# Weights split one stage early, and the last batch's turn ahead of its product, in a transformer block on one Trainium2 core

**Trace summary.** The page is one execution under the profiler, slowest core; times in us unless marked ns, Lnnn a source line. Parts: engine busy times, 40 slices in busy tenths (PEclk is TensorE's granted clock), DMA queues, the critical chain, the costliest instruction groups (busy, mean ns, idle before and its releaser), DMA issues. The chain is left out here.

```text
span 1491.8 us, 30487 instructions
## 1 busy us (share of the span) xinstructions
PE 1394.7 (93%) x12018; PEld 1181.3 (79%) x12018; DVE 930.8 (62%) x1745; ACT 867.9 (58%) x2421; POOL 361.5 (24%) x532
## 2 busy tenths in 40 slices
PE   6999999989999999999999998997899999998797
PEld 5787878767888888888888877997777777776687
DVE  3647473767766876777678764544566666676442
ACT  3646373756555565666566654443677767776454
POOL 1010010131211221112112200001565756564000
PEclk9999999999999999999999998998999999999899
DMA  9000000012000000000000002000100000000000
GB/s 253 13 1 1 1 2 1 2 32 98 9 9 9 9 9 9 9 11 14 2 14 11 2 1 86 1 0 13 30 18 9 17 17 18 17 10 2 1 25 25
DMA packets 25068, 30.27 MB, mean 20 GB/s; under 512 B 1408, under 2 KB 22880, under 8 KB 24672
## 3 DMA queue, kind: packets, MB, share of 16 engines
q1 hardware_dynamic: 24928, 28.33, 6.6%
HBM read 26.49 MB, written 1.84 MB: 19 GB/s over the span
## 5 line engine op out<-in xcount | busy, mean ns | idle before, releaser
L866 ACT ACTIVATE B_probs<-banks,B_neg_max 112x375 f32<-112x375 f32 x256 | 143.3, 573 | 110.6 <-DVE B_neg_max L986 110.6
L1802 DVE TENSOR_REDUCE D_neg_max<-banks 112x2 f32<-112x750 f32 x128 | 114.1, 934 | 84.4 <-PE banks L1936 84.4
L1706 ACT ACTIVATE D_probs<-banks,D_neg_max 112x375 f32<-112x375 f32 x256 | 143.2, 574 | 39.3 <-DVE D_neg_max L1802 39.3
L802 POOL TENSOR_TENSOR B_q_hi<-B_q_group,ones 128x224 fp32r<-128x224 f32 x64 | 38.0, 594 | 403.1 <-PE banks L1104 351.1
L986 DVE TENSOR_REDUCE B_neg_max<-banks 112x2 f32<-112x750 f32 x128 | 114.1, 933 | 25.1 <-PE banks L1104 23.7
L659 PE MATMUL banks<-B_ctxT,B_wk_hi 128*128 128x378 f32 x384 | 114.8, 353 | 3.8 <-DVE B_ctxT L711 2.2
L994 DVE TENSOR_SCALAR B_probs<-B_probs,B_rsums 112x375 f32<-112x375 f32 x256 | 104.5, 450 | 4.5
L1943 PE MATMUL banks<-ident,D_probs 112*126 112x112 f32 x768 | 97.0, 262 | 10.0 <-DVE D_probsT L1807 6.4
L659 PE MATMUL banks<-B_wv_hi,B_ctxT 128*126 128x512 f32 x288 | 105.9, 422 | 0.0
L1003 DVE TENSOR_TENSOR B_k_lo<-banks,B_k_hi 128x378 fp32r<-128x378 f32 x128 | 69.8, 548 | 53.4 <-ACT B_k_hi L880 53.4
L1127 PE MATMUL banks<-ident,B_probs 112*126 112x112 f32 x768 | 95.6, 260 | 6.6 <-DVE B_probs L994 5.3
(11 more groups left out here) (299 smaller groups left out, 3823.2 us busy)
## 6 DMA issues: line engine op xcount, KB each, us to landing
ctx<-in_ctx_dram SPq DMA_DIRECT2D x32, 189.0 KB
ctx<-in_ctx_dram SPq DMA_DIRECT2D x32, 92.2 KB
w_stage<-in_L_xattn_Wq_dram SPq DMA_DIRECT2D x2, 1024.0 KB, 8.1
w_stage<-in_L_xattn_Wp_dram SPq DMA_DIRECT2D x1, 2048.0 KB, 8.0
w_stage<-in_L_xattn_W_dram SPq DMA_DIRECT2D x2, 1024.0 KB, 6.3
out_dram<-x_tokens SPq DMA_DIRECT2D x4, 448.0 KB, 3.2
x_tokens<-in_x_dram SPq DMA_DIRECT2D x1, 1344.0 KB, 18.7
w_stage<-in_L_xattn_Wk_dram SPq DMA_DIRECT2D x1, 1024.0 KB, 9.5
```

What stands on the lines that cost most here:

```text
L866: nc.scalar.activation(P[:, c, 0:S], SB[0:N, c, 0:S], ACT.Exp, bias=nm[:, c:c + 1], accum_out=sm[:, c:c + 1]).then_inc(exp_done, 1)
L1706: nc.scalar.activation(P[:, m % 2, j, 0:S], SB[0:N, j, 0:S], ACT.Exp, bias=nm[:, m % 2, j:j + 1], accum_out=sm[:, odd, 4 * m + j:4 * m + j ...
L1802: nc.vector.tensor_reduce(nm[:, m % 2, 2 * half:2 * half + 2], SB[0:N, 2 * half:2 * half + 2, 0:S], AX.X, ALU.max, negate=True).then_inc(m ...
```

**Starting point.**

| | us |
|---|---|
| median of 3 runs | 1498.04 |
| lowest and highest of them | 1495.55, 2686.52 |
| the profiled execution's own time | 1493.63 |
| its span | 1491.8 |
| PE busy | 1394.7 (93%) |
| DVE busy | 930.8 (62%) |
| ACT busy | 867.9 (58%) |
| POOL busy | 361.5 (24%) |

**Task.**

```python
x = attn(ln(x,g1,b1), ln(x,g1,b1), Wq1, Wk1, Wv1, Wo1, bo1) + x   # 16 heads of 64
x = attn(ln(x,g2,b2), ctx, Wq2, Wk2, Wv2, Wo2, bo2) + x           # 16 heads of 64
h = ln(x,g3,b3) @ Wp + bp;  a, gate = split(h)                    # 256 -> 2 x 1024
x = a * gelu(gate) @ Wf + bf + x

q, k, v = x @ Wq + bq, ctx @ Wk + bk, ctx @ Wv + bv               # 16 heads of 16
out = softmax(q k' / 4) v @ Wo + bo
out = out + gelu(ln(out) @ W1 + b1) @ W2 + b2                     # 256 -> 1024 -> 256
x = x + out
```

**Change tried.** Five things are changed; what is computed stays the same.

1. The first half of the columns of C's Wp is split in B's last group: four ACT copies of 128 x 512 in the steps of its first batch, four DVE subtractions in the steps (13, 2), (13, 3), (14, 0) and (14, 1). They go into the tile of B's query weights, which are no longer needed there (`k.shared_w`). The other half follows in C's first two column blocks (`rest_weights`: ACT and DVE, one piece of 128 x 1024 each). Wf stays at C's start.
2. D's weights are split, and its first context turned and split, in the last group of C (class `NarrowStart`: `pe_turn`, `act_step`, `dve_step`); POOL zeroes at C's start; SP loads D's second context from there.
3. In D POOL's six copies of the value bias stand behind the first queries' split, and PE's wait for them moves from ahead of the first scores to the third step of the first two batches.
4. In D's last batch `second_turn` stands ahead of `product` on PE, and `pt_evac` ahead of the keys and of the output on DVE.
5. W1 is split and W2 rounded in D's last group (ACT in its second and third batch, POOL in its fourth); E itself makes only W2's remainder, on DVE.

```diff
+class NarrowStart:
...
+    def pe_turn(self, pe, banks):
+        k = self.k
+        pe.wait_ge(k.first_ctx_in[1], Context.LOADS)
+        for s in range(NS):
+            at = slice(ST * s, ST * (s + 1))
+            self.nc.tensor.transpose(banks[0][:, at], k.ctx_raw[:, s, 0:128], k.ident[0:ST, 0:ST])
+            ins = self.nc.tensor.transpose(banks[1][:, at], k.ctx_raw[:, s, C - 128:C], k.ident[0:ST, 0:ST])
+        ins.then_inc(self.turned, 1)
...
+    def act_step(self, act, j, banks):
+        nc, T = self.nc, self.T
+        if j == 2:
+            act.wait_ge(self.turned, 1)
+            nc.scalar.activation(T[:, 0, 0, :], banks[0][:, 0:SP], ACT.Copy).then_inc(self.c_hi, 1)
+            nc.scalar.activation(T[CR:128, 0, 2, :], banks[1][CR:128, 0:SP], ACT.Copy).then_inc(self.c_hi, 1)
+        if j == 3:
...
+            nc.scalar.activation(self.wkh[:, :, :], self.raw["k"], ACT.Copy).then_inc(self.w_hi, 1)
...
+        if j in (3, 6):
+            for s in range(2):
+                nc.scalar.activation(self.slots(self.wqh, j // 6, s), self.raw_slots(j // 6, s), ACT.Copy).then_inc(self.w_hi, 1)
+        if j == 6:
...
+            nc.scalar.activation(self.wvh[:, :, :], self.raw["v"], ACT.Copy).then_inc(self.w_hi, 1)
...
 def cross_attention(nc, k, a, nxt):
...
+                        if last and b == 0:
+                            to, at = next_columns(m)
...
+                            nc.scalar.activation(wqh[:, :, to], wp_raw[:, :, at], ACT.Copy).then_inc(wp_hi, 1)
...
                         pt_evac(i)
+                        if last and 6 <= i % (GB * MT) < 10:
+                            n = i % (GB * MT) - 6
+                            to, at = next_columns(n)
+                            dve.wait_ge(wp_hi, n + 1)
+                            nc.vector.tensor_tensor(wql[:, :, to], wp_raw[:, :, at], f32(wqh[:, :, to]), ALU.subtract
+                                                    ).then_inc(wp_lo, 1)
...
-            act.wait_ge(k.w_in[wp_name], 16)
-            for i, c in enumerate(parts):
-                nc.scalar.activation(wph[:, :, c], wp_raw[:, :, c], ACT.Copy).then_inc(w_hi, 1)
...
+            def rest_weights(half):
+                to, at = rest_columns(half)
+                nc.scalar.activation(rest_hi[:, :, to], wp_raw[:, :, at], ACT.Copy).then_inc(w_hi, 1)
...
                     elif g < NG - 1:
                         hidden(g + 1, 0)
+                    if g == 0 and j < 2 and gated:
+                        rest_weights(j)
+                    if gated and g == NG - 1:
+                        start.act_step(act, j, TB)
...
-            pe.wait_ge(w_lo, len(parts) // 2)
             product(0, 0)
...
-            pool.wait_ge(bv_in, 16)
-            for odd in range(2):
+
+            def value_biases(odd):
+                pool.wait_ge(bv_in, 16)
                 for s in range(NS):
                     nc.gpsimd.tensor_copy(v[:, odd, s, :, 1, :], bv[:, :, :]).then_inc(bv_set, 1)
...
                 queries_split(0, 0, 0, m)
+            value_biases(0)
+            value_biases(1)
...
+                        if g == NG - 1 and b == 3:
+                            c = slice(256 * m, 256 * (m + 1))
+                            pool.wait_ge(w1_hi, m + 1)
+                            nc.gpsimd.tensor_tensor(w1l[:, :, c], w1_raw[:, :, c], f32(w1h[:, :, c]), ALU.subtract
...
+                        if g == NG - 1 and b == 1:
...
+                            nc.scalar.activation(w1h[:, :, c], w1_raw[:, :, c], ACT.Copy).then_inc(w1_hi, 1)
+                        if g == NG - 1 and b == 2:
...
+                            nc.scalar.activation(w2h[:, c, :], w2_raw[:, c, :], ACT.Copy).then_inc(w2_hi, 1)
...
-                        if b != 3 and i:
+                        if (b != 3 or t == B - 1) and i:
                             pt_evac(i, (m - 1) % 2)
...
-            pe.wait_ge(bv_set, 2 * NS)
...
+                            if t < 2:
+                                pe.wait_ge(bv_set, NS * (t + 1))
...
-                        if b == 3:
+                        if b == 3 and t < B - 1:
                             product(g, b, t, m, odd)
                             second_turn(g, b, t, m)
...
-                        if b != 3:
+                        if b != 3 or t == B - 1:
                             second_turn(g, b, t, m)
                             product(g, b, t, m, odd)
```

236 lines of the change are left out of this document (146 added, 90 removed).

**Estimate beforehand.** TensorE (PE), busy 93% of the span, was taken as the bound. Removed 13.2 us, added costs making -8.0, and clock -1.6 gave -9.6 on 1493.6: 1484.0, plus 2 for the profiled execution's low time: 1486, range 1476 to 1498.

**Outcome.** Run time went down by 0.81%.

The changed kernel takes 1484.61 us in the median of five runs (1481.53 to 1485.40), against 1495.55 for the kernel before in the same session. The ratio is 0.9919, with a 95% interval of 0.9907 to 0.9932: 0.8% faster, by the bound of 2% no change. The forecast was 1486.0. The ratio compares fast runs alone; the one run of before at 2686.52 us, in the same session, is not among them.

What follows compares the result with a forecast made beforehand.

Steps and rivals of the forecast that it cites:

- start of C, with its clock: PE starts C at about 903.6 instead of 907.07, 3.5 us less, plus 0.8 for a faster clock.
- start of D: D's products start at 1038.5 instead of 1043.84, 5.3 us less, and the work up to the first scores moves along.
- last batch: D's last batch: turn ahead of product and the swapped last step save 2.1 us together.
- start of E, with its clock: PE starts E at 1392.2 instead of 1394.53, 2.3 us less, plus 0.8 for a faster clock.
- B, last group: Four ACT copies and four DVE subtractions added in B cost PE 1.0 us, bounds 0 and 5.3.
- C, first blocks: ACT and DVE weight pieces in C's first two steps make the rest late: +1.15 us, bounds 0 and 4.3.
- 2.49 - 0.82 = +1.7: D's first batch: POOL's six bias copies, 2.49 us, less its 0.82 us lead on PE; bounds 0 and 2.5.
- a fall of PE's clock in D's first batch: One of the prediction's signs of being wrong: PE's granted clock falling in D's first batch; no size given.
- the clock term: PE's first matmuls at C and E run partly at full clock: 0.8 us each, -1.6, bounds 0 and -4.4.
- Everything is covered: Rival: no added work is felt and the clock stays up, 17.6 us won, 1478.0; chance 0.12.
- D's start gains nothing: Rival: POOL stays 2.49 us late, so that start's net 3.6 us is lost, 1489.6; chance 0.14.
- A piece costs its whole length: Rival: pieces in B, C and D cost full length and no clock is won, 1499.4; chance 0.10.

Runs made afterwards that it cites:

- second trace: The changed kernel run again with no edit, for another trace of the same code: 1483.91 us in the median, ratio 0.9928.
- part 1 undone: Changed kernel with all four pieces of Wp split at C's own start: 1484.23 us, and 1486.97 us when run once more.
- the copies in the gap: Changed kernel with POOL's six bias copies moved from behind the fourth query split to behind the first: 1481.70 us, ratio 0.9914.
- at the front: Changed kernel with POOL's bias copies back ahead of its first key split, as before the change: 1481.56 us, ratio 0.9918.
- last run of five edits: As the four edits, plus POOL's zeroing moved behind the first group's reciprocal deviation: 1482.97 us, ratio 0.9917.
- part 2 undone: Changed kernel with D's weights split and first context turned at D's own start, zeroing and second context's load there too: 1489.11 us, ratio 0.9957.
- the gap with the later wait: Changed kernel with bias copies behind the first query split and PE's wait for wo moved from first scores to first projection: 1481.15 us, ratio 0.9905.
- the four edits: Changed kernel with the gap with the later wait, Wp's second-half remainders on POOL with PE's waits apart, B's pieces off third steps: 1480.45 us.
- part 5 undone: Changed kernel with W1 split and W2 rounded at E's own start: 1484.74 us, ratio 0.9932.

**Why the prediction was right, step by step.**

The sign and nearly the size came out: 10.6 us between the medians of all runs (1494.8 to 1484.2), 9.6 forecast. The steps, in us of the profiled executions (the changed kernel's two traces against the one of before):

| step | forecast | measured |
|---|---|---|
| start of C, with its clock | -3.5 - 0.8 | -4.3; -5.1 in the second trace |
| start of D | -5.3 | -7.9; -5.8 |
| D's first batch, bias copies | +1.7 | +2.9; +3.1 |
| last batch | -2.1 | -2.2 |
| start of E, with its clock | -2.3 - 0.8 | -4.8; -4.6 |
| B, last group | +1.0 | +0.7 |
| C, first blocks | +1.15 | +1.25 |
| C, six turns | +0.75 | +0.7 |
| D, ACT copies | +0.6 | +0.3 |
| B's start, not forecast | 0 | +1.55; +1.6 |

The last batch's 2.2 is 0.97 in the steps 60 to 63 and 1.24 in the last step: the turn came 7.75 us earlier (1380.24 to 1372.49) where the maxima of step 63 came 6.51 earlier. The start of E is the rest of that stretch, 6.0 less 1.24; its own part by the idleness is 4.20 - 1.95 = 2.25 us, as forecast. Over all traces that have the part, the start of C won 4.3 to 5.2, that of D 4.7 to 8.1 and that of E 3.0 to 5.0.

That the sum came so near is in part luck. The three starts were forecast at 12.7 us together and gave 17.0 and 15.5; D's first batch cost 1.2 to 1.4 more than forecast, and B's start took 1.6 back that the sum did not have.

*Right by their mechanism.* The three starts; the swap; the ACT piece ahead of the context's copies in the third step of B, with 0.5 of 0.6 us felt there; the six turns; the chain in C's first blocks, where DVE's remainder of the hidden block is the last link. It holds PE for 0.63 us ahead of the third output product, where the prediction had near 1:

```profile
920.68 0.47 PE L1596 MATMUL banks<-C_hidden_hi,C_wf_hi 128*128 128x448 f32 x1 [0.63 <-DVE C_hidden_lo L1528]
```

*Mis-sized: "2.49 - 0.82 = +1.7".* POOL is what PE waits for there, as forecast, but the wait is shorter and the loss larger. Where PE ran at the full clock until then it waited 1.10 to 1.12 us (part 1 undone, in both traces, and the last batch in the old order); in the two traces of the changed kernel it waited 0.77 and 0.89, because the turn ahead of it ran at half clock and took 1.0 us instead of 0.8 (and in the first its first scores had waited 0.16 longer for `wo`). Yet the two steps lost 2.9 and 3.1. The step counted a wait at its length and put the clock at nothing. In both traces of the changed kernel PE's clock went to 0.50 some 0.6 us ahead of the wait (at 1053.12 in the first, where the wait begins at 1053.69) and stayed there until 1059.95, over the dense work behind. The prediction itself had named a fall of PE's clock in D's first batch as a sign of being wrong; that sign came.

The other traces part the two. With neither wait nor half clock the two steps take 8.58 and 8.59 us (the copies in the gap, at the front, and in the last run of five edits); with waits of 0.33 and 0.42 for POOL and the full clock 9.07 (part 2 undone); with half clock and no such wait 9.50 and 9.56 (the gap with the later wait, and the four edits), and 9.73 with part 5 undone; with a wait of 1.1 and some three us of half clock 10.74 to 10.77. So at the full clock the waits cost no more than their length, and the half clock costs 0.9 to 2.3 us on top. That the wait brings the clock down is not shown: in three traces the clock had fallen before the wait began, in three it fell within the wait, and in three it fell near there with no such wait.

And the place itself was a choice that I took as given: POOL's gap ahead of the second query split, which hides the copies, was in the trace of before too, 3.81 us long, and six copies of 2.1 to 2.5 us in all fit in it:

```profile
1055.11 0.37 POOL L1597 TENSOR_TENSOR D_q_hi<-D_q_group,ones 128x112 fp32r<-128x112 f32 x1 [3.81 <-DVE D_q_group L1851]
```

*Mis-sized: the clock term.* I gave 0.8 each to C and E, and none to D. The rows show it at every change of stage, B's start included, whose order of work on PE is the same and which lost 1.55 us:

```profile
310.00:313.00 3.00, 3.00 (x12) 2.91 (x11) 1.61 (x3) 1.93 (x4) 0.00 (x0) 0.60 0.00 0
```

```profile
310.00:313.00 3.00, 3.00 (x18) 2.90 (x17) 1.91 (x5) 2.02 (x5) 0.00 (x0) 1.00 0.00 0
```

These are the same three microseconds of the changed kernel and of before: 12 matmuls against 18. All thirteen traces of the changed kernel and its variants have this half clock at B's start (32.2 to 33.6 us from A's last maxima to B's first), and the one trace of before has not; one trace cannot tell whether that was chance or comes with the change. At the end of D it went the other way, the last projection at 1.00 instead of 0.57:

```profile
1379.20:1381.20 2.00, 1.95 (x8) 1.30 (x8) 0.02 (x1) 0.00 (x0) 0.00 (x0) 1.00 0.00 0
```

```profile
1386.90:1390.30 3.40, 3.37 (x8) 2.30 (x8) 0.00 (x0) 0.00 (x0) 0.00 (x0) 0.57 0.00 0
```

So the profiled execution won 2.1 us at D's start that the second one did not. The sentence of the Trainium skill that the prediction cited ("TensorE: Matmul & The Clock Gate", Part 1, "What's actually happening"), that the number of slow matmuls differs from run to run, agrees with this. Whether a clock gain is owed at C's start stays open: against the one trace of before it won 0.9 and 1.7 us beyond its idleness (4.3 and 5.1 less 5.35 - 1.96), but with part 1 undone the same start took 26.2 us in one trace and 24.8 in the other, and against the second the gain is gone.

*Missed: the wait for `wo`.* I wrote that what is not moved stays covered. With D's start 5 us shorter the load came last at the first scores, by 0.72 us, of which 0.16 were PE's to win. That holds where D starts at the full clock; in the second trace POOL's query remainder is the last, with 0.55 us.

*The rivals.* "Everything is covered" fell with B, C and the copies. "D's start gains nothing" fell: D's two first stretches together went from 35.61 to 30.61 and 32.86. "A piece costs its whole length" fell in B, where 0.7 of 5.3 us were felt, and in D.

What stays open is what part 5 alone is worth in the median, and why PE's clock fell or held at a given change of stage or in D's first batch; no run here moves that by itself. A version that beats both kernels is the one with the copies in the gap and the later wait, 1481.15 us; with B's pieces off the third steps it should lose the 0.7 us there too, but that was run only together with the move to POOL, at 1480.45.

**What to carry to other kernels.**

Preparing the next stage's weights inside the stage in front wins the idle time of its start, and what it costs is decided by single links: sixteen pieces laid into B and D cost 1.0 us together, half of it at the one step where a piece stood ahead of the context's copies, and moving the pieces off that kind of step took B's share away. When work is moved out of the way of a start, look first whether the engine has a gap right there; POOL's idle 3.68 us were free, and the place behind them cost 2.5 us in the median. A place where PE waits can cost more than the wait: here 1.1 us of waiting or less went with a loss of 2.2 to 3.1, the rest of it half clock, and the row of the wait shows nothing of that. So read the granted clock beside the waits, and do not take the nearest wait for its cause without a run that parts the two.

**What had not been expected of the hardware.**

A DVE instruction of 0.63 us took 2.49 beside a POOL subtraction of 2.42, and four of 1.38 took 2.95 beside POOL's memsets. Three microseconds at B's start, with the same order of work on PE, held 18 matmuls in one execution and 12 in another, by the granted clock (1.00 and 0.60). PE's clock went to half in D's first batch where its longest idle stretch in the five us before was 1.23 us. Ten runs of one kernel spread over 4.3 us, with their mean clock between 0.987 and 0.991, which is more than most single edits here are worth; landmarks inside one trace told edits of 0.3 us apart.
